# Attention after three MLPs: two-step cycles with three score tiles, two PSUM banks for everything else, and input tiles read two chunks ahead

### What is the reference?

```python
def _mlp(x, w1, b1, w2, b2):                      # 1024 -> 4096 -> 1024
    h = jax.nn.gelu(x @ w1 + b1, approximate=False)
    return h @ w2 + b2
def attn_ref(x, ...):                             # 16 heads of 64
    q, k, v = (split_heads(_mlp(x, ...)) for q, k, v)
    attn = softmax(einsum('bhqd,bhkd->bhqk', q, k) * hd ** -0.5)
    out = einsum('bhqk,bhkd->bhqd', attn, v)
    return merge_heads(out) @ proj_w + proj_b
def ffn_ref(x, ...):
    s = x @ Win + bin_                            # 1024 -> 64
    h = relu(s[..., None] * W1 + b1)              # 64 x 16
    g = einsum('btmh,mh->btm', h, W2) + b2
    return g @ Wout + bout
x = x + layernorm(attn_ref(layernorm(x), ...))
x = x + layernorm(ffn_ref(layernorm(x), ...))
```

### What was edited?

The 2048 steps become 1024 cycles of two: `psS` has three tiles in place of two, and a cycle gives the scores of two steps and then the v matmuls of the two steps before. Fillers come at most four to a cycle. `psO` shrinks from two banks to one, which VectorE copies to SBUF at each head's end (`attn_copy`) before the division; `psF` and `psC` become one bank `psX` for the q layer, its row norms, projection, transposes, FFN and bias. In each pair of heads the first has q-layer matmuls, the second the projection or FFN work, and the row-norm matmul comes at the second's end; VectorE's layernorm chains move to the heads between. In the first pass each chunk's four input tiles are read two chunks ahead into the upper half of the (not yet used) `w2sb`, whose own loads start later, and chunk 1's transposes move towards the end of chunk 0. The second layers of the k, v and first q pass use the third score tile in place of `psO`.

```diff
-Q_FIRST = (1, 1, 2) * 8 + (0,) * 4
-Q_REST = ((0, 1, 0, 1) + (1, 2) * 4 + (1, 0, 1, 1, 1, 0, 1, 1) + (1, 2) * 4 + (0,) * 4)
-
-
-def q_block(g):
-
-    if g < 236:
-        oc, rel = divmod(g - 8, 28)
-        return (1, oc, rel) if 0 <= oc < 8 else None
-    n, rest = divmod(g - 236, 256)
-    return (n + 2,) + divmod(rest, 32) if n + 2 < TCN else None
+def q_block(p):
+
+    if p < 112:
+        oc, rel = divmod(p, 12)
+        return (1, oc, rel) if oc < 8 else None
+    n, rest = divmod(p - 112, 128)
+    return (n + 2,) + divmod(rest, 16) if n + 2 < TCN else None
...
-        psS = [ps(f"psS{i}", [128, 1024]) for i in range(2)]
-        psO = ps("psO", [128, 1024])
-        psF = ps("psF", [128, 512])
-        psC = ps("psC", [128, 512])
-        psT = psC[:].bitcast(BF16)
+        psS = [ps(f"psS{i}", [128, 1024]) for i in range(3)]
+        psO = ps("psO", [128, 512])
+        psX = ps("psX", [128, 512])
+        psP = psS[2]
+        psT = psX[:].bitcast(BF16)
...
             def x_load(n, m):
-                if n:
-                    e.wait_ge(v_nrm, 4 * (n - 1) + m + 1)
+                if n >= 2:
+                    e.wait_ge(v_nrm, 4 * (n - 2) + m + 1)
                 t0 = (n * 4 + m) * 128
-                e.dma_start(xa[m], x_d[t0:t0 + 128, :]).then_inc(d_xa[m], 16)
-
-            x_load(0, 0)
-            x_load(0, 1)
-            x_load(0, 2)
-            x_load(0, 3)
+                i = n % 2 * 4 + m
+                e.dma_start(xa[i], x_d[t0:t0 + 128, :]).then_inc(d_xa[i], 16)
+
+            for m in range(4):
+                x_load(0, m)
...
+            e.wait_ge(d_w1[1], 16)
+            for m in range(4):
+                x_load(1, m)
...
-                if gi < 7:
-                    for m in range(4):
-                        x_load(gi + 1, m)
-                else:
+                if gi == 7:
                     lt_load(8)
                 for j in range(8):
+                    if j == 2 and gi < 6:
+                        for m in range(4):
+                            x_load(gi + 2, m)
...
-            e.wait_ge(t_w1, 32)
             for j in range(4):
+                if j == 0:
+                    e.wait_ge(t_w1, 64)
+                if j == 2:
+                    e.wait_ge(v_nrm, 32)
                 e.dma_start(w2sb[:, j * 8192:(j + 1) * 8192], w2_d["k"][j]).then_inc(d_w2[j], 16)
             for j in range(8):
                 e.wait_ge(t_w1, 32 * 7 + 4 * (j + 1))
...
-                    if pi == 0 and tc < 7 and mc % 8 == 7:
-                        transposes((tc + 1) * 4 + mc // 8)
+                    if pi == 0 and tc < 7 and mc in ((19, 23, 27, 31) if tc == 0 else (7, 15, 23, 31)):
+                        transposes((tc + 1) * 4 + ((mc - 19) // 4 if tc == 0 else mc // 8))
...
+            def qk(g):
+                H, kk = divmod(g, 16)
+                s = H % 2
+                if g >= 3:
+                    e.wait_ge(a_ex, g - 2)
+                for u in range(2):
+                    mm = e.matmul(psS[g % 3][:, u * 512:(u + 1) * 512],
+                                  kd[s][u * 64:u * 64 + 64, kk * 128:(kk + 1) * 128],
+                                  qd[s][u * 64:u * 64 + 64, :], start=True, stop=True)
+                mm.then_inc(t_s, 1)
 
             def pv(g):
                 H, kk = divmod(g, 16)
...
                 e.wait_ge(a_ex, g + 1)
...
+                    if H:
+                        e.wait_ge(v_oc, H)
                 for u in range(2):
                     kc = kk + 16 * u
-                    mm = e.matmul(psO[:, s * 512:(s + 1) * 512], vh[s][:, kc * 128:(kc + 1) * 128],
+                    mm = e.matmul(psO[:], vh[s][:, kc * 128:(kc + 1) * 128],
                                   expS[g % 3][:, u * 512:(u + 1) * 512],
                                   start=(kk == 0 and u == 0), stop=(kk == 15 and u == 1))
                 mm.then_inc(t_pv, 1)
 
+            def x_free(p):
+                tc, w = divmod(p // 8, 16)
+                j = tc - 1
+                if w == 15:
+                    e.wait_ge(v_mb, tc + 2)
+                elif j >= 0 and w == 1:
+                    e.wait_ge(v_y, 8 * j + 2)
+                elif j >= 0 and w in (3, 5, 7):
+                    e.wait_ge(v_t3, 4 * j + w // 2)
+                elif j >= 0 and w == 9:
+                    e.wait_ge(v_sv, j + 1)
+                elif j >= 0:
+                    e.wait_ge(v_fy, 8 * j + 4 * (w // 2 - 4))
+
             def q_fill(n, oc, rel):
                 o = (n - 1) * 8 + oc
...
+                if rel < 8:
+                    for kc in range(4 * rel, 4 * rel + 4):
...
+                        mm = e.matmul(psX[:], w1sb[:, c0:c0 + 128], h_sb[:, kc * 512:(kc + 1) * 512],
                                       start=(kc == 0), stop=(kc == 31))
                         if oc == 7 and kc % 8 == 7 and kc < 31:
                             mm.then_inc(t_hq, 1)
                         if kc == 31:
                             mm.then_inc(t_q, 1)
...
+                elif rel == (9 if n == 1 else 15):
                     e.wait_ge(v_qs, o + 1)
...
+                    if n > 1:
+                        x_free(p)
+                    mm = e.matmul(psX[0:2, :], ind2_sb[:], sqb[:], start=True, stop=True)
+                    mm.then_inc(t_qn, 1)
+
+            def proj(j, m, half, c4):
+                for c in range(c4, c4 + 4):
+                    o0 = (j * 8 + c) % 12 * 512 + m * 128
+                    mm = e.matmul(psX[:], OT[:, o0:o0 + 128],
+                                  projw_sb[:, c * 1024 + half * 512:c * 1024 + (half + 1) * 512],
+                                  start=(c == 0), stop=(c == 7))
+                if c4:
+                    mm.then_inc(t_pj, 1)
+
+            def c_fill(j, w, kp):
+                if w in (1, 3, 5, 7) and 1 <= kp <= 4:
+                    m, half, c4 = w // 2, (kp - 1) // 2, (kp - 1) % 2 * 4
+                    if kp == 1:
+                        if m == 0:
+                            e.wait_ge(v_mul, 16 * (j + 1))
+                            e.wait_ge(d_w3, 64)
+                            e.wait_ge(v_mb, min(j + 2, TCN))
+                        if j < 6:
+                            e.wait_ge(v_qe, 8 * j + 10 + m)
+                    if kp == 3:
+                        e.wait_ge(v_y, 8 * j + 2 * m + 1)
+                    proj(j, m, half, c4)
...
+                f = kp - 3 if w == 11 and 3 <= kp <= 6 else kp + 2 if w == 13 and 2 <= kp <= 5 else -1
+                if f >= 0:
+                    m, half = divmod(f, 2)
+                    if f == 0:
                         e.wait_ge(v_g, j + 1)
...
+                    elif f != 4:
+                        e.wait_ge(v_fy, 8 * j + f)
+                    elif j < 6:
+                        e.wait_ge(v_qe, 8 * j + 16)
+                    e.matmul(psX[:], g_sb[:, m * 128:(m + 1) * 128],
                              wout_sb[:, half * 512:(half + 1) * 512],
                              start=True, stop=True).then_inc(t_f, 1)
 
...
+            for p in range(NCYC):
+                tc, rp = divmod(p, 128)
+                w, kp = divmod(rp, 8)
+                H = p // 8
                 s = H % 2
...
+                if p == 0:
                     e.wait_ge(a_ge, 768)
...
+                if kp == 0:
                     e.wait_ge(d_kd[s], 32 * (H // 2 + 1))
                     e.wait_ge(d_qd[s], 32 * (H // 2 + 1))
...
+                if p == 1:
+                    e.wait_ge(v_ev, 136)
+                qk(2 * p)
+                qk(2 * p + 1)
+                if p == 0:
                     norm_mm(71)
                     bias_mm(0)
...
+                else:
+                    if p == 1:
+                        e.wait_ge(v_rd, 72)
+                    pv(2 * p - 2)
+                    pv(2 * p - 1)
+                if p == 1:
+                    e.wait_ge(v_mb, 1)
+                qb = q_block(p)
+                if qb and p:
+                    if p == 1:
+                        q_fill(1, 0, 0)
                     q_fill(*qb)
...
+                if w == 15 and kp == 5 and tc + 1 < TCN:
                     bias_mm(tc + 1)
                 if tc:
...
+                    c_fill(tc - 1, w, kp)
...
+                e.activation(expS[g % 3][:], psS[g % 3][:], AF.Exp,
...
+            def attn_copy(H):
+                e.wait_ge(t_pv, 16 * (H + 1))
+                if H:
+                    e.wait_ge(v_mul, H)
+                e.tensor_copy(osb[:], psO[:]).then_inc(v_oc, 1)
+
             def attn_out(H):
                 s, (tc, h) = H % 2, divmod(H, 16)
                 c = h // 2
...
                 val, su = slice(s * 64, s * 64 + 64), slice(64 - s * 64, 128 - s * 64)
...
+                e.wait_ge(v_oc, H + 1)
+                if H == 0:
                     e.wait_ge(v_one, 3)
...
+                e.reciprocal(rec[val, :], osb[su, :]).then_inc(v_rc, 1)
                 e.wait_ge(v_rc, H + 1)
...
```

(141 more changed lines are left out.)

225 lines of the change are left out of this document (52 added, 173 removed).

### What did one profiled run look like?

How to read it: one execution, slowest core, us unless ns; L and a number is a source line. 1 busy time by engine, 2 the same in 40 slices (tenths; PEclk the granted TensorE clock), 3 DMA queues, 4 the chain that set the end, 5 groups by cost and what they waited for, 6 DMA issues and landing times.

```text
span 5282.9 us, 65855 instructions; the slowest of 8 cores (5251.4 to 5282.9 us)
## 1 busy us (share of the span) xinstructions
PE 4762.8 (90%) x21413; PEld 1766.0 (33%) x21847; DVE 1518.7 (29%) x3085; ACT 2765.7 (52%) x2867; POOL 206.6 (4%) x172
## 2 busy tenths in 40 slices
PE   5588999999999999999899898898888988988995
PEld 2234444444444444444222222222222222222221
DVE  2112111111110000001223444444444444444554
ACT  1223322211112211120798787787887877878995
POOL 0000000000000000000000000010000000100102
PEclk8778999999999999999999999999999999999997
DMA  6623520000062001125433243242342432422432
GB/s 137 147 80 106 141 61 17 17 16 17 16 122 66 25 25 32 30 63 140 114 95 126 70 136 101 81 145 80 94 134 74 133 101 81 145 81 85 120 105 74
DMA packets 131927, 453.20 MB, mean 86 GB/s; under 512 B 16852, under 2 KB 66132, under 8 KB 103572
## 3 DMA queue, kind: packets, MB, share of 16 engines
q1 hardware_dynamic: 116692, 361.39, 22.5%
q0 software_dynamic: 14912, 87.56, 7.9%
HBM read 409.57 MB, written 92.27 MB: 95 GB/s over the span
## 4 chain that ended last, share of the span: by engine, by line
PE 75%; DVE 11%; issue 6%; ACT 4%; DMA 3%; DVEq 1%; POOL 0%; SPq 0%; another core or an unknown queue 0%; ACTq 0%; POOLq 0%
PE psS L494 24%; PE psO L564 14%; PE psS L668 9%; PE psO L525 8%; PE psO L520 8%; PE psF L583 6%; ACT expS L752 4%; DVE rec L973 2%; DMA ost<-x 2%; PE psC L623 2%; DVE stats L982 1%; DMA xa_a<-x 1%; PE psO L540 1%; DVE nwt L815 1%; DVE rst L818 1%
## 5 line engine op out<-in xcount | busy, mean ns | idle before, releaser
L752 ACT ACTIVATE expS<-psS,mbias 128x1024 bf16<-128x1024 f32 x2048 | 2206.3, 1121 | 461.5 <-PE psS L668 455.2
L739 ACT ACTIVATE h_sb<-psS,b_sb 128x512 bf16<-128x512 f32 x768 | 527.6, 687 | 1847.7 <-PE psS L494 1832.3
L494 PE MATMUL psS<-lt,w1sb 128*128 128x512 bf16 x6016 | 1365.3, 387 | 16.1 <-DVE lt L843 8.8
L564 PE MATMUL psO<-expS,vh 128*128 128x512 bf16 x3922 | 1232.9, 393 | 20.8 <-issue 12.8
L494 PEld LDWEIGHTS psS<-lt,w1sb 128*128 128x128 bf16 x6144 | 608.0, 99 | 757.0 <-issue 110.5
L668 PE MATMUL psS<-qd,kd 64*128 64x512 bf16 x4096 | 828.2, 395 | 18.2 <-ACT expS L752 4.1
L583 PE MATMUL psF<-h_sb,w1sb 128*128 128x512 bf16 x1756 | 601.9, 383 | 51.6 <-DVE nmq L1078 49.0
L973 DVE RECIPROCAL rec<-psO 64x512 f32<-64x512 f32 x128 | 429.4, 3355 | 341.4 <-PE psO L564 339.6
L668 PEld LDWEIGHTS psS<-qd,kd 64*128 64x128 bf16 x4096 | 204.2, 93 | 857.8 <-issue 851.2
L525 PE MATMUL psO<-h_sb,w2sb 128*128 128x512 bf16 x2006 | 449.1, 379 | 2.3 <-issue 0.2
L520 PE MATMUL psO<-w2sb,h_sb 128*128 128x512 bf16 x2008 | 441.2, 379 | 2.2
(11 more groups left out here) (149 smaller groups left out, 1501.6 us busy)
## 6 DMA issues: line engine op xcount, KB each, us to landing
vh<-v_s SPq DMA_DIRECT2D x128, 1024.0 KB, 6.7
kd<-kT_s SPq DMA_DIRECT2D x256, 256.0 KB, 5.3
h_s<-h_sb SPq DMA_DIRECT2D x64, 512.0 KB, 2.7
h_sb<-h_s SPq DMA_DIRECT2D x28, 1024.0 KB, 7.3
lt<-lnxT_s SPq DMA_DIRECT2D x16, 1024.0 KB, 9.1
v_s<-ost SPq DMA_DIRECT2D x16, 1024.0 KB, 5.8
qd<-q_s SPq DMA_DIRECT2D x256, 64.0 KB, 4.7
x<-x POOLq DMA_DIRECT2D x32, 512.0 KB, 8.7
```

What stands on the lines that cost most here:

```text
L494: mm = e.matmul(psS[g // 2 % 2][:, (g % 2) * 512:(g % 2 + 1) * 512], w1sb[:, c0:c0 + 128], lt[gi % 2][:, kc * 512:(kc + 1) * 512], start=( ...
L564: mm = e.matmul(psO[:, s * 512:(s + 1) * 512], vh[s][:, kc * 128:(kc + 1) * 128], expS[g % 3][:, u * 512:(u + 1) * 512], start=(kk == 0 an ...
L739: e.activation(h_sb[:, mc * 512:(mc + 1) * 512], psS[g // 2 % 2][:, (g % 2) * 512:(g % 2 + 1) * 512], AF.Gelu, bias=b1_sb[:, pi * 32 + mc: ...
L752: e.activation(expS[g % 3][:], psS[g % 2][:], AF.Exp, bias=mbias[:, col:col + 1], scale=0.125).then_inc(a_ex, 1)
```

### What were the times without the change?

| what | us |
|---|---|
| kernel before, timed | 5335.62 (median of 2, 5312.31 and 5358.93) |
| the profiled execution | 5284.55, its span 5282.9 |
| ScalarE busy with the 2048 exps | 2206.3 |
| ScalarE idle before them | 461.5 |
| VectorE's 128 reciprocals, each | 3.355 |
| TensorE busy from 650 to 1600 us | 944.77 of 950, 4254 matmuls, granted clock 1.00 |
| TensorE busy from 2900 to 4100 us | 1049.3 of 1200, granted clock 0.94 |
| VectorE busy in the same 1200 us | 548.4 |

### What happened to the run time?

The kernel now needs 10.2% less time.

The changed kernel takes 4753.65 us (median of eleven executions). Set against the kernel before on the same chips the ratio is 0.898, 95% interval 0.894 to 0.903. The profiled execution took 4753.2 us, its span is 4751.6 us.

The account below looks back on a forecast made before the run. The prediction took attention as bound by TensorE in full cycles and ScalarE in the others, and the first pass by late input tiles. Sum: 5325 - 80 - 245 = 5000 us, 8 times in 10 between 4890 and 5120.

Parts of the forecast that it names:

- this wait (178 us): Attention: the row-norm matmul held TensorE 178 us for VectorE; after the change it comes a head's length after its input.
- a change between 64-row score matmuls and 128-row v matmuls: Attention, TensorE: changing between 64-row and 128-row work was put at 0.19 us, once per cycle of two steps.
- full cycle: Attention: two steps with four fillers take 2.20 + 0.19 = 2.39 us; about 590 such cycles make 1410 us.
- ScalarE's pace: Attention: ScalarE would set 1.077 us a step, 2206 us in all, but waits another 455 us for scores.
- light cycles: Attention: 434 cycles go at ScalarE's 2.15 us, 935 us in all; TensorE's clock will still drop in them.
- the allowance of 70 us: Attention: 70 us taken off the 316 us gain for late copies (single `psO`, single `psX`) and clock drops, leaving 245.
- The strongest way to the other side: Attention: late copies and evictions stall TensorE 3 us or more in 128 heads; near 5260 us, no separate chance given.
- the first pass, 80 us forecast: First pass: reading two chunks ahead and starting w2 later save 80 us; early tiles still share DMA engines with w1.
- TensorE's wait of 152 us for normalized tiles: First pass: TensorE waits 152 us because VectorE waits 146 us for input tiles queued behind weight loads.
- the later start of the w2 loads: First pass: starting w2 later, together with reading two chunks ahead, should remove most of the wait; 80 us for both.
- the starting point: Whole kernel: the sum started from 5325 us for the kernel before.

Follow-up runs that it names:

- run 58: Not a follow-up run: the words say that first-pass chunks 2 to 6 of the changed kernel now take 58 us each.

### Why the forecast had the direction right and was 247 us too slow

The forecast was 5000 us, 8 times in 10 between 4890 and 5120; the changed kernel takes 4753, below that range. "Full cycle" means here two attention steps with four filler matmuls between them (of the q layer, the projection or the FFN), and "light cycle" two steps with few or none.

**Main cause.** The largest single part of the gain is the end of TensorE's waits on VectorE in six of sixteen heads. In the kernel before, the row-norm matmul of the next chunk's q waited up to 7.5 us for a square that stood on VectorE behind a division and layernorm chains. During such waits TensorE's granted clock fell to half for some microseconds (0.95 on average in attention). Changing only VectorE's order in the kernel before, with two score tiles, single steps and the old PSUM layout, took it from 5265 to 5008 us, and attention from 2667 to 2411 us. That is 256 us, where the whole change took 374 off attention. The forecast named this wait (178 us), but its sum counts matmul slots and not waits, so it did not say that this was the larger part.

**The second cause is the two-step order and the third score tile together, and neither alone.** Starting from the changed kernel (4752 us), single steps gave 4929, two tiles gave 4935, and both together 4948. One step at a time there is a change between 64-row score matmuls and 128-row v matmuls in every step; the forecast put it at 0.19 us and it is 0.21 (ten slots of 0.216 us make a cycle of 2.37 us, two single steps 2.58). A full cycle was forecast at 2.39 us. But grouping puts two score pairs ahead of the v matmuls, and with two tiles the second pair must wait for the exp just before, 0.60 us in each light cycle. With three tiles that wait is gone. The forecast gave the third tile no price of its own; beside the two-step order it is worth 182 us. The changed kernel is above the sum of ideal cycles by little: 590 x 2.37 + 434 x 2.01 = 2271 us against 2292 measured.

**The two causes do not simply add.** The order alone is worth 256 us in the kernel before. The two-step order with the third tile is worth 198 us of attention in the changed kernel (2490 to 2292). Together that is 454, and attention lost only 374. Seen from this end, all of the change but these two took attention from 2667 to 2490 us, 177 us and not 256. So the rest of the change gives 80 us back: reordering VectorE in the old kernel (attention 2411 us) beats the changed kernel with single steps and two tiles (2490). The likely reason is that the change bunches its fillers in some heads and leaves others to ScalarE (21.2 and 16.3 us a head there, mostly 18 to 20 in the reordered old one). That comparison also holds the new PSUM layout, so this is argued and not shown. No run has the old spread of fillers with two steps and three tiles.

**First wrong step: ScalarE's pace.** The forecast took 1.077 us a step, the exps' busy time over 2048, as the pace of a ScalarE that never waits. The changed kernel shows twenty exps in one piece (ScalarE, then TensorE in the same stretch):

```profile
3504.11 20.39 ACT L786 ACTIVATE expS<-psS,mbias 128x1024 bf16<-128x1024 f32 x20 [0.25 <-PE psS L567]
```

```profile
3507.70 1.27 PE L582 MATMUL psO<-expS,vh 128*128 128x512 bf16 x4
3508.90 0.87 PE L567 MATMUL psS<-qd,kd 64*128 64x512 bf16 x4
3509.71 1.27 PE L582 MATMUL psO<-expS,vh 128*128 128x512 bf16 x4
```

An exp lasts 1.11 us, and the next starts 1.00 to 1.01 us after it did: (20.39 - 1.11) / 19 = 1.01. Two steps without fillers take 2.01 us (the v matmuls start at 3507.70 and 3509.71), not the 2.15 of the forecast. An exp that overlaps its neighbour adds 1.01 us to the busy time, and one before an idle gap adds its whole 1.11. In the kernel before, 854 of the 2048 exps came after a wait, so busy time over count overstates the pace. For 434 light cycles that makes 434 x 0.14 = 61 us. The Trainium skill, "ScalarE: Activation LUTs", section "What ACT_TABLE_LOAD costs", says that back-to-back ACTIVATEs overlap by about 93 ns. This trace agrees: 1.11 - 1.01 is 0.10 us.

**Second: the allowance of 70 us.** The forecast took it off the gain for late copies of the single `psO` and for clock drops in light cycles. Between ideal cycles and the measurement lie 21 us. TensorE waits 31.8 us for the copy in 62 places, part of which may be hidden by the exps that ScalarE still has before it. The clock did not drop in light cycles: the mean granted clock in attention is 0.99. The strongest way to the other side, stalls of 3 us in each of 128 heads, did not come. The heads in which VectorE has two layernorm chains, a copy and a division do load it for about their length, as the forecast feared. Where the fillers are gone the late copy does show: in the last query chunk, heads 3, 5 and 7 take 21 us in the changed kernel and 16.4 before. It is the one chunk that got slower, 281 us against 262. Head 3 of that chunk in the changed kernel (VectorE, then TensorE):

```profile
4435.80 0.81 DVE L1020 TENSOR_SCALAR ln<-x,mv,rst 128x1024 bf16<-128x1024 f32 x1 [0.18 <-DVE rst L852]
4436.53 0.68 DVE L1002 COPY osb<-psO 128x512 f32<-128x512 f32 x1
```

```profile
4437.36 1.86 PE L582 MATMUL psO<-expS,vh 128*128 128x512 bf16 x4 [2.42 <-DVE osb L1002]
```

The copy stands behind the chain that ends at 4436.6, and TensorE waits 2.42 us for it; its granted clock is at half for 3.4 us from 4437.1 on. In the other chunks the heads with two chains also carry the q layer and last 18.8 us in place of 15.9, and the longest wait for a copy is 0.7 us.

**Third: the first pass, 80 us forecast, 158 measured,** of which 20 are a disturbance of the profiled core in the kernel before, so 138 is the part of the change. The forecast saw TensorE's wait of 152 us for normalized tiles and took half of it back for sharing the DMA engines with the first weights. That was the wrong term: the wait fell to 32 us, by 120. On core 5, which was not disturbed, TensorE's idle time in the eight chunks fell from 140 to 19 us, and its busy time from 476 to 459 us for the same matmuls, as the mean granted clock rose from 0.88 to 0.99. The forecast allowed nothing for the clock here. Nor was the stall one of the chunk behind the w2 loads alone: each chunk's tiles were asked for when the chunk before began, and were needed for transposes some 15 us into it, so chunks 2 to 6 ran about 68 us each and now run 58.

Of the two things that the forecast said would do it, the later start of the w2 loads does nothing by itself: with these loads one chunk later and nothing else the kernel before took as long as ever (ratio 1.001), its 120 us stall moved by one chunk. With tiles read two chunks ahead and the first half of w2 early again the changed kernel stayed at 4753 us. So reading ahead is what counts. The move of chunk 1's transposes towards the end of chunk 0 was not measured apart from it; what it did for chunk 0 (101 us before, 75 now) stays open.

**Fourth: the starting point.** The forecast started from 5325 us, between the two times then known; the profiled execution, from which all rows come, took 5284.55. 61 (ScalarE's pace) + 49 (70 allowed, 21 measured) + 78 (first pass, 20 of it the disturbance) + 40 (start) + 12 (a full cycle at 2.37 us and not 2.39) make 240 of the 247 us.

### What carries over to other kernels?

Before restructuring a pipeline, list its periods one by one (here heads): a few long ones among equal ones point to a wait in an in-order engine's queue, and moving the work ahead of it may give much of the gain: here 257 us for three edited lines. Grouping steps to change less often between kinds of matmul can need one more buffer than the ungrouped order. Here grouping alone gave 13 us, the buffer alone 18 and both 195, so judge them as one change. A burst of loads started later only moved its stall; tiles asked for two chunks ahead were not held up by it. Take an engine's pace from start to start in an unbroken run, not from its busy time over a count.

### What did the hardware show?

- A matmul of 512 columns follows the last at 0.216 us. A pair of 64-row matmuls on rows 0 to 63 and 64 to 127 takes the time of one: two show 0.39 us from first start to last end, where two 128-row ones show 0.60. Each change between 64-row and 128-row work adds about 0.1 us to that: scores to v 0.32 us, filler to scores 0.31, in both kernels.
- ScalarE's exps of 128x1024 last 1.11 us and start 1.00 to 1.01 us apart.
- In a wait of TensorE of 7.11 us the granted clock went from 1.00 to 0.50 before the wait ended, and the first matmuls after it ran at that level, the lower of two (0.6 us in place of 0.38). A stretch of light cycles, in which ScalarE sets the pace, kept a granted clock of 1.00; the table of stretches of the changed kernel (length, busy time of TensorE, weight loads, VectorE, ScalarE and GpSimd, granted clock, DMA share, GB/s):

```profile
3508.00:3522.00 14.00, 13.21 (x61) 3.78 (x61) 8.28 (x24) 14.00 (x15) 3.98 (x5) 1.00 0.40 112
```
